# A graph-attention layer: byte masks turned in pairs, the epilogue moved from GpSimd to VectorE and ScalarE, complements one unit late

**Trace summary.** The page is one execution under the profiler, slowest core; times in us unless marked ns, Lnnn a source line. Parts: engine busy times, 40 slices in busy tenths (PEclk is TensorE's granted clock), DMA queues, the critical chain, the costliest instruction groups (busy, mean ns, idle before and its releaser), DMA issues.

```text
span 1344.1 us, 45269 instructions
## 1 busy us (share of the span) xinstructions
PE 1235.9 (92%) x16771; PEld 1164.8 (87%) x16771; DVE 1261.3 (94%) x1912; ACT 1062.1 (79%) x774; POOL 253.1 (19%) x204
## 2 busy tenths in 40 slices
PE   8539999999999999999999999999999999999995
PEld 8539989888998988889898988989898899989884
DVE  4799999999999999999999999999999999999997
ACT  6468878878887787888788788878878887878873
POOL 0660021121202121120212112021211211121120
PEclk9859999999999999999999999999999999999997
DMA  6337777778677777768787777877777786777750
GB/s 175 109 101 224 237 217 221 220 222 241 202 233 218 226 226 217 236 209 230 208 235 214 227 225 218 236 214 228 220 229 225 208 247 200 235 218 221 224 162 17
DMA packets 160962, 281.33 MB, mean 209 GB/s; under 512 B 5168, under 2 KB 29872, under 8 KB 160944
## 3 DMA queue, kind: packets, MB, share of 16 engines
q1 hardware_dynamic: 143616, 272.65, 68.7%
q10 hardware_dynamic: 17328, 8.46, 2.1%
HBM read 276.89 MB, written 4.19 MB: 209 GB/s over the span
## 4 chain that ended last, share of the span: by engine, by line
DVE 38%; PE 37%; issue 16%; DVEq 4%; POOL 2%; ACT 2%; ACTq 1%; DMA 0%; POOLq 0%
DVE shared L650 31%; PE acc L904 15%; PE acc L901 14%; PE psT L884 6%; DVE shared L654 4%; POOL scratch L295 2%; DVEq L650 1%; PE acc L830 1%; DVE bn L678 1%; DVEq L653 1%; ACT rest_part L458 1%; DVE scratch L664 1%; DVEq L646 1%; DVEq L700 1%; PE psT L818 1%
## 5 line engine op out<-in xcount | busy, mean ns | idle before, releaser
L901 PE MATMUL acc<-values,shared 128*128 (+1 forms) x4096 | 964.9, 273 | 50.7 <-DVE shared L654 50.7
L904 PE MATMUL acc<-values,shared 128*128 (+1 forms) x8192 | 971.0, 222 | 0.0
L904 PEld LDWEIGHTS acc<-values,shared 128*128 128x128 f16 x8192 | 798.6, 98 | 60.3 <-issue 3.2
L650 DVE SCALAR_TENSOR_TENSOR shared<-s_row,neg_t,x_edge 128x512 f16<-128x512 f16 (+1 forms) x1024 | 793.0, 815 | 20.7 <-ACT x_edge L429 10.3
L429 ACT COPY x_edge<-psT 128x2048 f16<-128x2048 f16 x256 | 477.9, 1867 | 222.3 <-PE psT L884 179.7
L413 ACT ACTIVATE mask<-slabs,edge_bias 128x2048 f16<-128x2048 int32 x256 | 515.3, 2013 | 0.0
L901 PEld LDWEIGHTS acc<-values,shared 128*128 128x128 f16 x4096 | 402.6, 98 | 60.5 <-issue 60.5
L654 DVE TENSOR_TENSOR shared<-shared,x_edge 128x1024 f16<-128x1024 f16 x512 | 379.6, 741 | 17.5
L884 PE MATMUL psT<-ident_h,mask 128*128 128x128 f16 x4096 | 308.7, 220 | 36.1 <-ACT mask L413 36.1
L884 PEld LDWEIGHTS psT<-ident_h,mask 128*128 128x128 f16 x4096 | 252.1, 98 | 36.7 <-ACT mask L413 26.4
L327 POOL TENSOR_TENSOR scratch<-mean_wh,empty 128x512 f32<-128x512 f32 x15 | 15.6, 1039 | 577.3 <-DVE rden L673 577.3
(11 more groups left out here) (84 smaller groups left out, 335.8 us busy)
## 6 DMA issues: line engine op xcount, KB each, us to landing
slabs<-in_adj_dram SPq DMA_DIRECT2D x256, 1024.0 KB, 5.3
x_edge<-in_x_dram SPq DMA_DIRECT2D x16, 256.0 KB, 2.9
scratch<-in_x_dram ACTq DMA_DIRECT2D x16, 256.0 KB, 3.4
out_dram<-scratch ACTq DMA_DIRECT2D x15, 256.0 KB, 5.1
out_dram<-scratch ACTq DMA_DIRECT2D x2, 128.0 KB, 1.9
w_in<-in_L_gnn_W_dram ACTq DMA_DIRECT2D x1, 64.0 KB, 3.2
a_in<-in_L_gnn_a_dram ACTq DMA_DIRECT2D x1, 1.0 KB, 4.3
```

The costliest lines, as they stand in the source:

```text
L650: nc.vector.scalar_tensor_tensor(pos[u][:, at], s_row[:, bass.ds(g[0] * GROUP, GROUP)], neg_t[:, bass.ds(c0 + c, 1)], e[:, at], ALU.is_le, ...
L901: mm(acc[r][:, 0:2 * C1], mask_of[0], values_of[:, :, 0:2, :], start=start, stop=False, skip_group_check=True)
L904: ins = mm(acc[r][:, 2 * C1:3 * C1], mask_of[1], values_of[:, :, k, :], start=False, stop=stop and k == 3, skip_group_check=True)
```

**Old kernel.**

- measured time: 1347.67 us (1347.1 to 1347.8)
- span of the profiled execution: 1344.1 us
- PE matmul busy: 1235.9 us (92%)
- DVE busy: 1261.3 us (94%)
- ACT busy: 1062.1 us (79%)
- POOL busy: 253.1 us (19%)
- mean traffic: 209 GB/s
- chain that ended last: DVE 38%, PE 37%, issue 16%

**Reference program.**

```python
# x: (8192, 128) f32, adj: (8192, 8192) int32 of 0 and 1, W: (128, 128), a: (256, 1)
Wh = x @ W
e = (Wh @ a[:128, 0])[:, None] + (Wh @ a[128:, 0])[None, :]
e = where(e > 0, e, 0.2 * e)
e = where(adj > 0, e, -9e15)
h = elu(softmax(e, axis=1) @ Wh)
out = layernorm(x + h, axis=-1)          # no weights, eps 1e-5
```

**Modification.**

- The mask is written as int8 instead of f16. Two neighbouring bytes are taken as one 16-bit word, and TensorE transposes words: 8 transposes of 128x128 words for a slab where there were 16 of 128x128 f16. ScalarE's copy out of PSUM reads the result as int8, with a stride of two bytes, and writes f16. Rows are dealt to partitions four at a time (`g p r`), in `x`, `adj` and the output, so that the chunks agree with the order of the bytes.
- The `neg` matrix of a unit (the complement) is made after the `pos` matrices of the next unit. `x_edge` goes from two buffers to four.
- The wide steps on GpSimd are gone; GpSimd keeps only a power of 512 numbers in each group. ScalarE takes both positive sums and the negative sum of a block out of PSUM, scaled; makes both halves of the ELU with the division as its scale; and does the layernorm's last step with a scale and a bias. VectorE adds the parts, fills, joins the ELU and adds the residual.

```diff
-        mask = [sb(f"mask{k}", [P, RB, SC * P], F16) for k in range(2)]
+        mask = [sb(f"mask{k}", [P, SLAB], I8) for k in range(2)]
+        mask_pairs = [mask[k][:, :].bitcast(F16).rearrange("p (r w) -> p r w", r=RB) for k in range(2)]
...
-        psT = [ps(f"psT{k}", [P, SLAB], F16) for k in range(2)]
+        psT = [ps(f"psT{k}", [P, SLAB // 2], F32) for k in range(2)]
+        turned_pairs = [psT[k][:, 0:SLAB // 4].bitcast(F16) for k in range(2)]
+        turned_bytes = [psT[k][:, 0:SLAB // 4].bitcast(I8).rearrange("p (w i b) -> p w b i", w=SU, b=UC)
+                        for k in range(2)]
...
-        adj_rows = adj.rearrange("(r p) m -> p r m", p=P)
+        adj_rows = adj.rearrange("(g p r) m -> p g r m", p=P, r=RB)
...
             def epilogue(g):     # GpSimd, its semaphores left out
-                chain(tt(fill[:, :, :], mean_wh[:, :].unsqueeze(1).broadcast_to(full), rows(empty[:, :]), ALU.mult))
-                chain(tt(fill[:, :, :], fill[:, :, :], mix[:, :, 0:D], ALU.add))
-                chain(tt(rscale[:, :], rden[:, :], wh_max[:, 0:1].broadcast_to(few), ALU.mult))
-                tt(h[:, :, :], fill[:, :, :], rows(rscale[:, :]), ALU.mult).then_inc(h_ready, 1)
-                chain(tt(h[:, :, :], hneg[:, :, :], number(0, full), ALU.add))
-                chain(tt(h[:, :, :], h[:, :, :], hpos[:, :, :], ALU.add))
-                tt(h[:, :, :], h[:, :, :], x_res[:, :, :], ALU.add).then_inc(res_ready, 1)
-                chain(tt(veps[:, :], mv[:, :, 1], number(1, few), ALU.add))
-                tt(rstd[:, :], veps[:, :], number(2, few), ALU.pow)
-                chain(tt(y_out[:, :, :], h[:, :, :], rows(mv[:, :, 0]), ALU.subtract))
-                tt(y_out[:, :, :], y_out[:, :, :], rows(rstd[:, :]), ALU.mult).then_inc(y_ready, 1)
+            def inverse_root(g):
+                pool.wait_ge(mv_ready, g + 1)
+                nc.gpsimd.tensor_tensor(rstd[:, :], veps[:, :], half_down[:, 0:1].broadcast_to([P, RB]), ALU.pow
+                                        ).then_inc(rstd_ready, 1)
...
-                nc.scalar.activation(mask[k % 2][:, :, :], slab[k][:, :, :], ACT.Tanh,
+                nc.scalar.activation(mask[k % 2][:, :].rearrange("p (r m) -> p r m", r=RB), slab[k][:, :, :], ACT.Tanh,
                                      bias=edge_bias[:, 0:1], scale=EDGE_GAIN).then_inc(mask_ready, 1)
...
-                    act.wait_ge(neg_ready, SU * (n - EB + 1))
-                nc.scalar.copy(edge[k % EB], psT[k % 2][:, :]).then_inc(edge_ready, 1)
+                    act.wait_ge(neg_ready, SU * (n - ER + 1))
+                nc.scalar.copy(edge[k % ER].rearrange("p (w b i) -> p w b i", w=SU, b=UC), turned_bytes[k % 2]
+                               ).then_inc(edge_ready, 1)
...
-                    for part, k, factor in ((neg_part, 2, beta), (rest_part, 1, alpha)):
-                        nc.scalar.activation(part[:, r, :], acc[r][:, k * C1:(k + 1) * C1], ACT.Copy,
-                                             scale=factor[:, bass.ds(g * RB + r, 1)]).then_inc(part_ready, 1)
+                    nc.scalar.activation(pos_parts[:, r], acc[r][:, 0:2 * C1].rearrange("p (k w) -> p k w", k=2), ACT.Copy,
+                                         scale=alpha[:, bass.ds(g * RB + r, 1)]).then_inc(part_ready, 1)
+                    nc.scalar.activation(neg_part[:, r, :], acc[r][:, 2 * C1:3 * C1], ACT.Copy,
+                                         scale=beta[:, bass.ds(g * RB + r, 1)]).then_inc(part_ready, 1)
 
             def elu(g):
-                act.wait_ge(h_ready, g + 1)
-                nc.scalar.activation(hpos[:, :, :], h[:, :, :], ACT.Relu).then_inc(elu_parts, 1)
-                nc.scalar.activation(hneg[:, :, :], h[:, :, :], ACT.Relu, scale=-1.0).then_inc(elu_parts, 1)
-                act.wait_ge(elu_parts, 3 * g + 2)
-                nc.scalar.activation(hneg[:, :, :], hneg[:, :, :], ACT.Exp, scale=-1.0).then_inc(elu_parts, 1)
+                act.wait_ge(scale_ready, 2 * g + 2)
+                for r in range(RB):
+                    act.wait_ge(fill_ready, RB * g + r + 1)
+                    nc.scalar.activation(h[:, r, :], fill[:, r, :], ACT.Relu, scale=neg_rscale[:, r:r + 1]
+                                         ).then_inc(elu_parts, 1)
+                    nc.scalar.activation(hpos[:, r, :], fill[:, r, :], ACT.Relu, scale=rscale[:, r:r + 1]
+                                         ).then_inc(elu_parts, 1)
+                act.wait_ge(elu_parts, (2 * RB + 1) * g + 2 * RB)
+                nc.scalar.activation(h[:, :, :], h[:, :, :], ACT.Exp, scale=-1.0).then_inc(elu_parts, 1)
 
             def store(g):
+                for r in range(RB):
+                    nc.scalar.activation(y_out[:, r, :], h[:, r, :], ACT.Identity, bias=shift[:, r:r + 1],
+                                         scale=rstd[:, r:r + 1]).then_inc(y_ready, 1)
...
+            def complement(n, u, k):
                 dve.wait_ge(pos_ready, UC * n + UC)
+                e = edge[k][:, (u % SU) * UW:(u % SU + 1) * UW]
                 nc.vector.tensor_tensor(neg[u], pos[u], e, ALU.is_lt).then_inc(neg_ready, 1)
 
-            def combine(g, blocks=range(RB)):
-                for r in blocks:
-                    dve.wait_ge(part_ready, 2 * (RB * g + r) + 2)
-                    nc.vector.scalar_tensor_tensor(mix[:, r, :], acc[r][:, 0:C1], alpha[:, bass.ds(g * RB + r, 1)],
-                                                   neg_part[:, r, :], ALU.mult, ALU.add).then_inc(mix_ready, 1)
+            def combine(g):
+                dve.wait_ge(part_ready, 2 * RB * g + 2 * RB)
+                nc.vector.tensor_tensor(mix[:, :, :], pos_parts[:, :, 0, :], pos_parts[:, :, 1, :], ALU.add
+                                        ).then_inc(half_sum, 1)
...
+            def fills(g):
+                for r in range(RB):
+                    nc.vector.scalar_tensor_tensor(fill[:, r, :], mean_wh[:, :], empty[:, r:r + 1], mix[:, r, 0:D],
+                                                   ALU.mult, ALU.add).then_inc(fill_ready, 1)
...
+            def join_elu(g):
+                dve.wait_ge(elu_parts, (2 * RB + 1) * (g + 1))
+                nc.vector.scalar_tensor_tensor(h[:, :, :], h[:, :, :], -1.0, hpos[:, :, :], ALU.add, ALU.add
+                                               ).then_inc(elu_joined, 1)
+
+            def residual(g):
+                dve.wait_ge(elu_joined, g + 1)
+                dve.wait_ge(x_res_landed, 16 * (g + 1))
+                nc.vector.tensor_tensor(h[:, :, :], h[:, :, :], x_res[:, :, :], ALU.add).then_inc(res_ready, 1)
...
+            def body(g, b, half, first=False, after=None):
                 for u in range(UB):
+                    compare((g, g * SLABS + at * EB + u // SU), n, at * (UC * UB) + UC * u, u, k, first)
+                    if not (first and u == 0):
+                        complement(n - 1, (u - 1) % UB, (k - (u % SU == 0)) % ER)
...
+                body(g, 0, 0, after={1: (combine,), 2: (total,), 3: (total_done, guard)})
+                body(g, 0, 1, after={0: (invert,), 1: (scales, fills)})
+                bodies(g, 1)
+                body(g, 2, 0, after={0: (join_elu,), 1: (residual,), 2: (statistics,), 3: (stats_done,)})
+                body(g, 2, 1, after={0: (aggregate,), 1: (variance,), 3: (shifts,)})
+                bodies(g, 3)
...
-                for c in range(half * UC, half * UC + UC):
-                    for r in range(RB):
-                        at = (c * RB + r) * P
-                        ins = nc.tensor.transpose(psT[k][:, at:at + P], mask[k][:, r, c * P:(c + 1) * P], ident_h[:, :])
+                for r in range(RB):
+                    at = (half * RB + r) * P
+                    ins = nc.tensor.transpose(turned_pairs[k][:, at:at + P], mask_pairs[k][:, r, half:2 * P:2],
+                                              ident_h[:, :])
...
-                        pe.wait_ge(mix_ready, taken + r)
+                        pe.wait_ge(part_ready, 2 * (taken + r))
```

More of the change, by code:

```diff
@@ L10 @@
 I32 = mybir.dt.int32
+I8 = mybir.dt.int8
 AX = mybir.AxisListType
@@ L49, in gat_kernel @@
     EB = UB // SU
+    ER = 4
     C1 = D + 1
@@ L89, in gat_kernel @@
         neg_all = halves[:, EB * SLAB:2 * EB * SLAB]
+        late_edges = halves[:, 2 * EB * SLAB:(2 * EB + ER - 2) * SLAB]
         UW = UC * GROUP
@@ L113, in gat_kernel @@
         assert EB * SLAB <= 2 * XR * GROUP
-        edge = [x_edge[:, :].bitcast(F16)[:, k * SLAB:(k + 1) * SLAB] for k in range(EB)]
+        edge = [x_edge[:, :].bitcast(F16)[:, k * SLAB:(k + 1) * SLAB] for k in range(2)]
+        edge += [late_edges[:, k * SLAB:(k + 1) * SLAB] for k in range(ER - 2)]
         x_t = [sb(f"x_t{k}", [P, GROUP], F32) for k in range(2)]
@@ L129, in gat_kernel @@
                   for b in range(VB)]
[L130 to L137, removed]
+        assert 3 * RB * C1 + 5 * GROUP <= VB * 2 * SC * C1
+        pos_parts = scratch[:, 0:2 * RB * C1].rearrange("p (r k w) -> p r k w", k=2, w=C1)
```

(115 more changed lines are left out.)

131 lines of the change are left out of this document (36 added, 95 removed).

**Forecast.** TensorE, ScalarE and VectorE were all to lie between 4.1 and 4.35 us a slab, taken as 4.45; 0.43 us less than 4.88, times 256 slabs, saves 110 us, giving 1237 us, range 1195 to 1285.

**Outcome.** The edit cost 1.1% of the run time.

The changed kernel took 1361.49 us (median of 4 runs, 1360.26 to 1362.48), the kernel before 1347.38 us: a ratio of 1.0106 with a 95% interval of 1.0091 to 1.012. It is 14 us slower; 1237 us were forecast.

A forecast was written before the change was run, and what follows sets the result against it.

The forecast's parts named there:

- I take 4.45 us a slab: Middle of the run, epilogue in every group: a slab falls from 4.88 to 4.45 us, 0.43 us less.
- the later complement lengthens the way from a transpose to its product: Between TensorE's transposes and products: named as a reason for taking 4.45 us a slab, with no size of its own.
- The contention: VectorE beside GpSimd's wide steps: without them compares fall from 825 to 747 ns, complements from 744 to 692.
- The engines' busy times: Per slab: TensorE 4.1 us with half the transposes, ScalarE about 4.2, VectorE about 4.3 with more epilogue.
- the sum: Whole kernel: 0.43 us less a slab times 256 slabs, 110 us saved; start and tail about the same; 1237 us.
- The rival that was named: ScalarE's strided byte copy from PSUM takes 3 us, not 1.86; kernel about 1455 us; slower by over 0.2%: 0.09.
- The tail: End of the run, taken together with the start: stays about the same, within 5 us.

**Why the prediction was wrong.**

**The main cause.** The late complement took away TensorE's slack and cost more than the byte pairs and the new epilogue saved. With the complement put back into its own unit, and everything else of the change kept, the kernel took 1270.92 us; with the late complement kept and TensorE's products moved from two to three slabs behind their transposes (the lag) it took 1203.43 us. The change itself took 1361.49. So its pairs and its epilogue, with the two more edge buffers, are worth 76 us against 1347, and its late complement costs 90 us at the lag that it had. The kernel with the longer lag also has the epilogue's steps one slab later on ScalarE and two units later on VectorE, as the sums are ready that much later; the two were not measured apart.

**The step that failed** is "I take 4.45 us a slab"; a slab in the middle of the run took 4.9 us. The 4.45 was made of the engines' busy times (4.1 us for TensorE, 4.2 for ScalarE, 4.3 for VectorE) and 0.1 us for everything that ties them. The prediction said in the same breath that the later complement lengthens the way from a transpose to its product, and put no number on it. The number could be worked out from rows of the kernel before. A copy of 1.87 us, two compares of 1.42 together and a complement of 0.69, with the hand-overs, make 4.2 us; TensorE's two units in between, 4.56 us before, were to shrink to 4.1. In the changed kernel the trace has 4.17 against 4.11. The late complement made the way longer at the same stroke as halving the transposes shortened the time to walk it. 81 slabs came in 400 us, with all three engines idle part of the time.

**How sharp the edge is.** With two slabs of lag, keeping the complement late only inside a slab gave 1306.64 us, and putting it half a unit earlier 1307.04. In both, the slabs of the group without an epilogue ran at 4.11 us again, where the change had 4.33 (105.63 to 153.25, 11 slabs). 0.22 us times 256 slabs makes 56 us, an estimate; 55 were gained. What remained lost came with the bursts of the epilogue, and a third slab of lag took that away too (1202.77 with the half-late complement). The missing 0.06 us is therefore only part of the matter: with 16 transposes a slab the way of 4.2 us fits into 4.56, and quiet slabs did stay at 4.56, yet the late complement cost 67 us on the kernel before and 83 with the new epilogue, in the groups that carry an epilogue. What counts is the slack that is left for a burst. One burst of the changed kernel can be followed from ScalarE's ELU to TensorE:

```profile
736.25 0.39 PE L889 MATMUL psT<-ident_h,mask 128*128 128x128 f16 x4
736.31 0.39 ACT L433 ACTIVATE scratch<-scratch,neg_rscale 128x128 f32<-128x128 f32 x1
...
739.31 1.85 ACT L394 CAST shared<-psT 128x2048 f16<-128x2048 int8 x1
...
741.19 1.41 DVE L635 SCALAR_TENSOR_TENSOR shared<-s_row,neg_t,shared 128x512 f16<-128x512 f16 x2 [2.71 <-ACT shared L394]
742.52 0.69 DVE L643 TENSOR_TENSOR shared<-shared,x_edge 128x1024 f16<-128x1024 f16 x1
...
743.36 0.28 PE L907 MATMUL acc<-values,shared 128*128 x1 [2.28 <-DVE shared L643]
```

The slab's transposes end at 736.64. The ELU's nine pieces on ScalarE hold the copy back to 739.31, VectorE stands 2.71 us for it, and TensorE 2.28 us for the complement behind the compares. The price of each burst was not measured alone.

**What was right.** *The contention.* I read the compares' 825 ns, against 747 in the group without an epilogue, as GpSimd's wide steps in VectorE's way. They fell to 746 and 745 when these steps went, and stayed at 825 with the byte pairs alone, where GpSimd kept its epilogue. The 825 is a mean of two kinds: in the kernel before, two compares beside GpSimd's steps took 2.87 us, and two with GpSimd idle 1.41.

```profile
483.33 1.04 POOL L327 TENSOR_TENSOR scratch<-mean_wh,empty 128x512 f32<-128x512 f32 x1 [35.13 <-DVE rden L673]
483.63 2.87 DVE L650 SCALAR_TENSOR_TENSOR shared<-s_row,neg_t,x_edge 128x512 f16<-128x512 f16 x2 [0.39 <-issue]
484.44 1.51 POOL L328 TENSOR_TENSOR scratch<-scratch 128x512 f32<-128x512 f32 x1
...
489.98 1.41 DVE L650 SCALAR_TENSOR_TENSOR shared<-s_row,neg_t,x_edge 128x512 f16<-128x512 f16 x2
```

The Trainium skill (SBUF — State Buffer, "Who interferes with whom") says that a VectorE instruction with two SBUF inputs contends with a GpSimd instruction that reads SBUF. This trace agrees: the compare has two such inputs, `s_row` and `x_edge`.

*The engines' busy times.* The undisturbed pace of 4.11 us a slab is the 4.1 that the sum had for TensorE with half the transposes, and pairs alone took 1324.87 us. With three slabs of lag a slab took 4.26 us (94 in 400 us), and the engines were busy 4.19 (TensorE), 4.13 (ScalarE) and 4.20 (VectorE) of it, near the 4.1, 4.2 and 4.3 of the sum. So it was the term for what ties the engines that was wrong, and not the work.

*The rival that was named*, a slow copy of single bytes out of PSUM, did not happen: 1.87 us where 1.86 were taken before. The strongest way to the other side was the lag, and it was not on the list.

**The tail** was to stay within 5 us: 17.2 us after the last group before, 20.5 after, so 3.3 us of the loss come from there. This part of the sum held.

**The parts do not add.** The new epilogue alone is worth 47 us (1300.37 us), pairs alone 22, both 76; each kernel then loses between 32 and 90 us to the late complement. The 47 and the 76 include two more edge buffers, which the kernel before and the one with pairs alone do not have. The kernel before has ScalarE wait for a free one (14.1 of the 400 us in the middle), so the buffers may have a share in the gain; no run measures it. The 47 also include the new dealing of the rows. With pairs and late complement in place, the new epilogue's gain is gone: 1356 without it, 1361 with it.

**What to carry to other kernels.**

Before an instruction is moved later to fill a gap, walk the way from producer to consumer through all engines and compare it with the work that the consumer's engine has in between; do the same when that work is made shorter, since each microsecond saved there is a microsecond of slack less. Watch for a step that crosses a tile's border: a late instruction that waits for the next tile's data costs a whole hand-over, not its own 0.7 us. Here the copy, the compares and the complement together made 4.17 us. When all engines turn out less busy and slower, look in the waits for a ring, in which each engine waits for the next, and lengthen the lag before touching the work. Here TensorE's products one slab later, with the epilogue's steps moved to match, turned 1361 us into 1203 with no buffer added.

**What the runs showed of the hardware.**

After idle stretches TensorE's clock was lower. Slices of the changed kernel (busy us of each engine, then the granted clock, the share of DMA and GB/s):

```profile
core 0: us, PE busy (x) PEld busy (x) DVE busy (x) ACT busy (x) POOL busy (x), PEclk, DMA share, GB/s
...
400.00:800.00 400.00, 359.94 (x4530) 325.31 (x4528) 343.93 (x606) 340.41 (x272) 5.04 (x5) 0.97 0.67 220
730.00:740.00 10.00, 9.93 (x135) 9.21 (x133) 7.74 (x12) 8.47 (x13) 0.00 (x0) 1.00 0.69 230
740.00:745.00 5.00, 2.72 (x29) 2.26 (x27) 3.81 (x6) 5.00 (x4) 0.00 (x0) 0.86 0.34 109
745.00:750.00 5.00, 5.00 (x57) 4.58 (x56) 3.99 (x7) 2.29 (x2) 0.00 (x0) 0.80 0.86 288
```

TensorE was at full clock and busy until 740, stood still for almost half of the next 5 us (2.28 us for the complement behind ScalarE's ELU), and had 0.80 on average in the 5 us after, so part of them at the lower of its two levels. The unit of products after the wait took 3.35 us (743.36 to 746.71), where the unit before took 1.83 (738.87 to 740.70). Over the middle 400 us the clock was 0.97; with three slabs of lag 1.00. So the low clock follows the waits and adds to them. By estimate it adds 9 us in these 400: some six such stretches stand there, of 1.5 us each. But it is not what the loss rests on. With 16 transposes a slab and the new epilogue the mean was 1.00 both with the late complement and without it, and lateness still cost 83 us (1383.69 against 1300.37).

Transposing pairs of bytes as 16-bit words costs for each transpose what an f16 one does (222 ns in the profile, against 220), with a stride of two words in the operand that is read; and ScalarE reads single bytes with a stride of two out of PSUM as fast as f16 in a row (1.87 us for 128x2048).
